# A graph network on one core: the one-hot columns of the edges written by ScalarE in place of VectorE

### What does this kernel compute?

```python
h = jnp.maximum(_layernorm(x), 0.0)
# layer 0
msg = relu(concatenate([h[src], edge_attr]) @ W_msg + b_msg)
mean_msg = segment_sum(msg, dst) / maximum(counts, 1.0)[:, None]
u = layernorm(concatenate([h, mean_msg]) @ W_upd + b_upd) * gamma + beta
x = x + relu(u + h)
# layer 1
h = jnp.maximum(_layernorm(x), 0.0)
x = x + gcn_conv(relu(gcn_conv(h, W1, b1)), W2, b2)
```

### What was edited?

For all iterations but the first, VectorE's one comparison a group (the iota against the destinations) goes. ScalarE writes the same columns with four activations, one a tile, of the absolute value of destination minus column number, and a fifth over the whole group, Relu(1 - value), which is 1 at a distance of 0 and 0 at any other whole number. Between the fourth and the fifth it waits on a semaphore for its own results. It does so after the messages of a group and before the group's copy of the cells. VectorE waits for the columns of two iterations ago before it overwrites the destinations.

```diff
+        hot_apart = sem("m_hot_distances")
+        FIRST_HOTS = NG
...
                     if m == 0:
                         dve.wait_ge(dst_in[q], i * 16 + 16)
+                        if k >= 2:
+
+                            dve.wait_ge(hot_ready, (k - 1) * NG)
...
                         between(k, q, i, n, 1)
-                        ahead = after(k, q, i, n)
-                        if ahead and ahead[0]:
-                            edge_hots(*ahead)
                         between(k, q, i, n, 2)
...
+                def edge_hots(k, q, i, n):
+
+                    c = groups_of(k)[n]
+                    at_least(act, scattered, k * NG + (n + 1 - HB))
+                    act.wait_ge(columns, k * COLUMNS + 1)
+                    for t in range(c):
+                        last = act.activation(hot[:, n % HB, t, :], iota[:, 0:SPAN], ACT.Abs,
+                                              bias=dst_loc[:, q, n * GT + t:n * GT + t + 1], scale=-1.0)
+                    last.then_inc(hot_apart, 1)
+                    act.wait_ge(hot_apart, k * NG + n + 1 - FIRST_HOTS)
+                    at_least(act, hot_ready, FIRST_HOTS)
+                    act.activation(hot[:, n % HB, 0:c, :], hot[:, n % HB, 0:c, :], ACT.Relu, bias=ones[:, 0:1],
+                                   scale=-1.0).then_inc(hot_ready, 1)
...
                         if c and k:
                             messages(k, n, c)
+                        ahead = after(k, q, i, n)
+                        if ahead and ahead[0]:
+                            edge_hots(*ahead)
                         for b, p in pairs_before(k, n):
                             copy_pair(b, b % 2, b // 2, p)
                         update(k, n)
```

### Where does the old version spend its time?

How to read it: one execution, slowest core, us unless ns; L and a number is a source line. 1 busy time by engine, 2 the same in 40 slices (tenths; PEclk the granted TensorE clock), 3 DMA queues, 4 the chain that set the end, 5 groups by cost and what they waited for, 6 DMA issues and landing times.

```text
span 2173.0 us, 53854 instructions
## 1 busy us (share of the span) xinstructions
PE 1860.2 (86%) x16333; PEld 1424.5 (66%) x16333; DVE 1478.9 (68%) x7456; ACT 1040.8 (48%) x2381; POOL 1531.2 (70%) x1574
## 2 busy tenths in 40 slices
PE   5899888888888888898888898888988988888877
PEld 5577666666666666666666666666666666666766
DVE  7588776766766766766766776767676767777521
ACT  6566454545444554544544544544544545545300
POOL 7577777777777777777777777777777777777100
PEclk9999999999999999999998999999999999999889
DMA  7345444444445445445445445445446446445894
GB/s 210 82 143 150 130 133 125 133 123 134 128 119 147 127 118 144 138 117 148 132 124 153 138 118 158 131 124 163 119 138 168 118 137 174 121 135 156 313 363 172
DMA packets 282986, 320.86 MB, mean 148 GB/s; under 512 B 158059, under 2 KB 220693, under 8 KB 282694
## 3 DMA queue, kind: packets, MB, share of 16 engines
q1 hardware_dynamic: 225656, 211.42, 31.9%
q0 software_dynamic: 50016, 102.53, 17.6%
q10 hardware_dynamic: 7022, 3.42, 0.5%
HBM read 273.05 MB, written 44.15 MB: 146 GB/s over the span
## 4 chain that ended last, share of the span: by engine, by line
POOL 59%; issue 19%; PE 15%; DVE 3%; DMA 3%; ACT 1%; POOLq 0%; DVEq 0%; ACTq 0%
POOL work L572 59%; DMA work<-y_table,src_rows 3%; PE bank L1400 2%; PE bank L1392 2%; PE cell_banks L1409 2%; PE bank L1422 2%; PE cell_banks L1579 2%; PE bank L1579 1%; PE bank L1612 1%; DVE cell_hot L809 1%; DVE low_hot L812 0%; PE bank L1380 0%; PE bank L1515 0%; DVE stats L639 0%; PE bank L1379 0%
## 5 line engine op out<-in xcount | busy, mean ns | idle before, releaser
L572 POOL DMA_INDIRECT work<-y_table,src_rows x1531 | 1491.4, 974 | 481.6 <-issue 459.2
L809 DVE TENSOR_SCALAR cell_hot<-cell_key,cell_of 128x392 bf16<-128x392 f16 x2352 | 649.8, 330 | 14.6 <-PE cell_banks L1409 7.8
L1400 PE MATMUL bank<-work,wu_cat 128*128 128x512 f32 x766 | 456.5, 680 | 236.9 <-DMA work<-y_table,src_rows 236.4
L1241 ACT ACTIVATE cells<-cell_banks 128x784 fp8e4<-128x784 f32 x392 | 323.1, 824 | 566.7 <-PE cell_banks L1409 566.7
L1392 PEld LDWEIGHTS bank<-wm_bot,work 128*128 128x128 f32 x3126 | 448.8, 207 | 202.9 <-issue 202.9
L1409 PE MATMUL cell_banks<-cell_hot,low_hot 128*128 128x392 bf16 x2352 | 477.3, 340 | 9.5 <-DVE low_hot L812 9.3
L812 DVE TENSOR_SCALAR low_hot<-iota_b,key_low 128x128 bf16<-128x128 bf16 x2352 | 482.9, 277 | 0.0
L1392 PE MATMUL bank<-wm_bot,work 128*128 128x128 f32 x3126 | 449.0, 291 | 0.0
L1227 ACT ACTIVATE msgs<-bank 128x512 f32<-128x512 f32 x391 | 233.6, 597 | 414.7 <-PE bank L1400 400.2
L1422 PEld LDWEIGHTS bank<-hot,msgs 128*128 128x128 f32 x3126 | 403.9, 193 | 31.0 <-issue 5.7
L1422 PE MATMUL bank<-hot,msgs 128*128 128x48 f32 x3126 | 387.6, 267 | 2.8 <-DVE aggT L823 2.8
(11 more groups left out here) (247 smaller groups left out, 1197.0 us busy)
## 6 DMA issues: line engine op xcount, KB each, us to landing
work<-in_edges_T SPq DMA_DIRECT2D x195, 512.0 KB
adjacency<-cells SPq DMA_DIRECT2D x47, 784.0 KB
work<-y_table,src_rows POOLq DMA_INDIRECT x1531
keys<-in_pairs SPq DMA_DIRECT2D x784, 3.0 KB
work<-adjacency SPq DMA_DIRECT2D x15, 784.0 KB, 9.5
aggT<-adjacency SPq DMA_DIRECT2D x9, 784.0 KB, 8.7
spare<-adjacency SPq DMA_DIRECT2D x9, 784.0 KB, 9.8
hT<-adjacency SPq DMA_DIRECT2D x8, 784.0 KB, 8.2
```

The lines of the kernel that those rows point to most:

```text
L572: pool.indirect_dma_start(gathered[n][:, t, :], None, table[:, :], bass.IndirectOffsetOnAxis(ap=src_rows[:, q, n * GT + t:n * GT + t + 1], ...
L809: dve.tensor_scalar(cell_hot[:, w % HB, t, :], cell_key[:, :], cell_of[:, q, w, t:t + 1], None, ALU.is_equal)
L1241: act.activation(cells[:, q, :, 2 * p:2 * p + 2, :].rearrange("p a w d -> p w a d"), pair.rearrange("p w (a d) -> p w a d", d=SUB), ACT.Co ...
L1400: pe.matmul(pm[n % 2][:, 0:c * D], ident, gathered[n][:, 0:c, :].rearrange("p t f -> p (t f)"), start=False, stop=True).then_inc(joined, 1)
```

### What were the times without the change?

| what | value |
|---|---|
| median of 3 runs | 2176.18 us |
| profiled execution, its span | 2175.42 us, 2173.0 us |
| TensorE busy | 1860.2 us (86%) |
| VectorE busy | 1478.9 us (68%) |
| of it the one-hot columns of the edges, L802 | 391 x 340 ns, 132.7 us |
| ScalarE busy | 1040.8 us (48%) |
| ScalarE busy from 600 to 1000 us | 195.89 us |
| GpSimd busy | 1531.2 us (70%) |
| chain of work that ended last | GpSimd 59%, issue 19%, TensorE 15%, VectorE 3%, DMA 3%, ScalarE 1% |

### What was predicted before the run?

The prediction took GpSimd's gathers to bound the kernel, with VectorE's 133 us saved off that path and ScalarE's 650 us added fitting into its waits, so the time hardly moved: 2177 us, range 2165 to 2210 us.

### What happened to the run time?

Faster: a run takes 0.91% less time than it did.

The kernel after takes 2153.34 us, the median of 4 runs (2150.88 to 2155.43), against 2174.06 us, the median of 4 (2169.86 to 2179.37), for the kernel before: ratio 0.9909, 95% interval 0.9891 to 0.9927. The profiled execution took 2152.45 us, its span is 2150.2 us (before 2173.0 us).

What follows compares the result with a forecast made beforehand.

Steps and rivals of the forecast that it cites:

- GpSimd sets the pace: Where the change acts, GpSimd's 1531 gathers, 974 ns each with about 0.30 us between, take about 5.1 us per group of four.
- VectorE is not on that path: The change takes 0.34 us a group, 133 us in all, off VectorE, which is busy 68% of the span.
- GpSimd's time stays: GpSimd's time for the gathers, about 5.1 us per group of four, was to stay unchanged.
- a little may come back: Some gathers on GpSimd may run shorter with fewer VectorE instructions beside them; no size given.
- ScalarE has room for the new activations: ScalarE's added 1.7 us a group, 650 us in all, fits into its waits; a group takes 4.2 us, under 5.1 us.
- TensorE's waiting for gathers shrinks: TensorE's 106.5 us of waiting for gathers between 600 and 1400 us was to shrink; no amount given.
- The other side: Small activations near 488 ns make a ScalarE group 5.3 us, setting the pace at about 2250 us; slower had 0.30 chance.

### Why was the prediction wrong?

**The main cause.** VectorE's comparison, 340 ns with two inputs from SBUF, held the gathers of GpSimd that start beside it, and GpSimd's gathers set the pace. When ScalarE writes the columns the comparison is gone, the mean gather falls from 974 to 958 ns, and 1531 of them make 25 us, beside 22.8 us by which the span fell (2173.0 to 2150.2 us). With the comparison left out of the kernel before, and nothing in its place, the kernel took 2155.35 us against 2170.25 us. With the comparison put back into the kernel after, beside ScalarE's activations and with its result unused, the time was 2166.28 us; with a one-input maximum of the same length in that place, 2154.69 us. Two comparisons in a row cost 40.9 us more than one. In the kernel after, gathers that start beside an instruction with both inputs in SBUF (280 ns) take 1005 to 1017 ns, and beside one of the same kind and output with an input in PSUM (348 ns) 940 to 947 ns. So it is the instruction's two inputs from SBUF, not VectorE's time and not the moment when the columns are ready. The page "SBUF — State Buffer" of the Trainium skill, section "Who interferes with whom", says that a VectorE instruction with two SBUF inputs contends with a GpSimd instruction that reads SBUF, and that a reduction never contends on trn2. The runs here agree: a gather, which reads its row numbers from SBUF, takes 1.18 us beside the comparison and 0.94 us beside the reduction. The same section also reports an earlier probe in which a two-tensor instruction did not stall a DMA; for indirect gathers these two times decide against carrying that over.

**"GpSimd sets the pace": right.** Of its idle time 22.4 us in 2173 us lay outside the issue gap before; after, it was 12.4 us and one wait of 14.1 us that the profile puts down to issue. The span followed its row, 22.8 us against 25.2 us.

**VectorE is not on that path, so 133 us off it are worth nothing and "GpSimd's time stays": wrong, and this is the step that failed.** The sum took the 974 ns of a gather as a property of the gather. That figure is a mean: in the trace of the kernel before the median is 947 ns, and the sum above 945 ns is 45 us, 44.7 us of it in gathers that overlap the comparison or the cells' wide columns (`cell_hot`) on VectorE. Gathers that started within 100 ns after a comparison's start took 1144 ns in the mean, those up to 100 ns ahead of it 1214 ns. GpSimd's row names no wait for VectorE, and VectorE's reads from SBUF still lengthened its instructions. The prediction did name the effect, as "a little may come back"; it put no number on it. A number was there to be had: one gather every 1274 ns and a comparison of 340 ns give, for a hold until the comparison ends, 340 / 1274 x 170 = 45 ns a comparison and 17 us over 383 of them, an estimate that would have moved the forecast to about 2159 us.

**ScalarE has room for the new activations: right.** The four small activations took 328 ns each (0.30 us was estimated), the fifth 455 ns (0.40 us). ScalarE went from 1040.8 to 1537.5 us busy, less than the 1690 us of the sum, because neighbouring activations overlap: the four last 1.00 us together. Its wait for the cells' products between 600 and 1400 us fell from 227.9 to 25.2 us, so the work went into idle time. With the columns written by nobody after the first iteration the kernel took 0.9932 of the time before (0.9906 to 0.9959), with ScalarE writing them 0.9909 (0.9891 to 0.9927): no cost that can be seen.

**"TensorE's waiting for gathers shrinks": hardly.** It went from 106.5 to 97.1 us between 600 and 1400 us.

**The other side, small activations of nearer 488 ns that make ScalarE the pace, about 2250 us: did not come.** At 328 ns an activation it was not near.

**What stays open.** The maximum put behind the comparison in the kernel before made it faster, 0.9962 (0.9945 to 0.9978). Of the 45 us above 945 ns some 22 us remain in the kernel after. The trace says where: the 251 gathers that start in the first 400 ns of a run of three `cell_hot` comparisons (128x392, one tensor from SBUF and a number per partition) take 1016 ns in the mean, the other 1280 take 946 ns. So these columns seem to hold gathers too, although they read only one tensor, and a one-input maximum in front of them may let a gather in. That is argued from traces, not shown: no run changed the cells' columns. It is also open why the whole change brought 20.7 us and leaving the comparison out 14.9 us, if that difference is real.

### What carries over to other kernels?

When an engine issues one kind of instruction all day and sets the pace, compare the mean of its row with its shortest instances: the difference can be a cost that others cause, even engines that the row's waits never name. Where GpSimd's gathers are that row, try VectorE instructions with two inputs from SBUF on another engine, or in a form with one input or with one from PSUM; two of them in a row cost more than twice as much as one. One input is no guarantee: the cells' wide columns seem to hold gathers as well. A change that takes such an instruction off an engine that is not on the path can still shorten the path.

### What did the runs show of the hardware that was not expected?

- To a single comparison a gather is sensitive only near its start. In the kernel before, a gather that started 200 to 300 ns behind a comparison's start, with some 100 ns of it left, took 948 ns, and where the comparison started 300 to 600 ns into a gather that gather was longer than 945 ns by 0 to 10 ns in the mean; one that started up to 100 ns behind it took 1144 ns. The page "SBUF — State Buffer" of the Trainium skill, section "SBUF: two separate sides", has the side that comes first hold the shared pair for its whole instruction; the comparison keeps its 340 ns in these traces with a gather already running beside it, so neither seems to be blocked for the other's whole length here.
- The hold grows faster than linearly: one comparison a group costs about 15 us and a second behind it 41 us. With two in a row, single gathers reach 1.96 us where another VectorE instruction with two inputs from SBUF runs just ahead of them.
- The gap between two gathers, 0.30 us, is the same in all these runs; what moves is the gather itself.
- An activation of 128x48 with an operand per partition takes 328 ns and one of 128x192 takes 455 ns, and four small ones in a row take 1.00 us from the first's start to the last's end, more than twice the one large one for the same elements.
